# Layer norms of a graph network: the variance as one number per node on partitions, spread over the features by products with the unit matrix

### Which function is being tuned?

```python
def _layernorm(x, axis=-1, eps=1e-05):
    m = jnp.mean(x, axis=axis, keepdims=True)
    v = jnp.var(x, axis=axis, keepdims=True)
    return (x - m) / jnp.sqrt(v + eps)
...
x = _layernorm(x + _L0_gnn_ref(x, ...))
x = _layernorm(x + _L1_gnn_ref(x, ...))
x = _layernorm(x + _L2_gnn_ref(x, ...))
x = _layernorm(x + _L3_gnn_ref(x, ...))
# inside _L3_gnn_ref
h = jax.nn.relu(x @ ip_w1 + ip_b1)            # 256 features
h = layer_norm(h, ip_ln_w, ip_ln_b)
h = h @ ip_w2 + ip_b2                         # 128 features
h = jnp.clip(jax.nn.relu(layer_norm(h, pn_w, pn_b)), -10.0, 10.0)
g = gat_conv(h, ...) + h
g = jax.nn.elu(layer_norm(jnp.clip(g, -10.0, 10.0), n1_w, n1_b))
g2 = gat_conv(g, ...) + g
return jax.nn.elu(layer_norm(jnp.clip(g2, -10.0, 10.0), n2_w, n2_b))
```

### Which lines change?

The means, the subtraction and the squares stay. The average of the squares now has the squares as the stationary matrix, one block of 128 nodes at a time, and a single column of 1/128 as the moving one: the result is one column per block, 25 columns in all, with nodes on partitions. Root and reciprocal work on these 128 x 25 numbers. A further product for each block, with the block's column of `rstd` broadcast to 128 x 128 as the stationary matrix and the unit matrix as the moving one, puts each node's factor on all 128 partitions of PSUM, from where VectorE multiplies. Root and reciprocal wait for all seven chunks of squares. Nine semaphores of the setup are merged into one (`setup`, counted up to 9), with the same order of events.

```diff
+        spread = rings[:, 2 * RING * P - 2 * BUCKETS:2 * RING * P]
+        root, rstd = spread[:, 0:BUCKETS], spread[:, BUCKETS:2 * BUCKETS]
+        var_ps = ps[:, 8 * 512 - BUCKETS:8 * 512]
...
             def norm(xs, n):      # TensorE
 
                 avg = ones[:, 0:P] if len(xs) == 1 else ones[:, P:2 * P]
-                for part, sem in ((0, "norm_mean"), (1, "norm_var")):
-                    for c, (a, b) in enumerate(CHUNKS):
-                        if part:
-                            pe.wait_ge(S("norm_sq"), norm_chunk(n, c))
-                        for k, pair in enumerate(xs):
-                            last = pe.matmul(ps[:, a:b], avg, pair[part][:, a:b], start=(k == 0),
-                                             stop=(k == len(xs) - 1))
-                        last.then_inc(S(sem), 1)
+                for a, b in CHUNKS:
+                    for k, (x, q) in enumerate(xs):
+                        last = pe.matmul(ps[:, a:b], avg, x[:, a:b], start=(k == 0), stop=(k == len(xs) - 1))
+                    last.then_inc(S("norm_mean"), 1)
+                for c, (a, b) in enumerate(CHUNKS):
+                    pe.wait_ge(S("norm_sq"), norm_chunk(n, c))
+                    for j in range(a // P, b // P):
+                        for k, (x, q) in enumerate(xs):
+                            last = pe.matmul(var_ps[:, j:j + 1], q[:, j * P:(j + 1) * P], avg[:, 0:1], start=(k == 0),
+                                             stop=(k == len(xs) - 1), skip_group_check=True)
+                last.then_inc(S("norm_var"), 1)
+                pe.wait_ge(S("norm_rstd"), n)
+                for a, b in CHUNKS:
+                    for j in range(a // P, b // P):
+                        last = pe.matmul(ps[:, j * P:(j + 1) * P], rstd[:, j:j + 1].to_broadcast([P, P]), ident, start=True,
+                                         stop=True, skip_group_check=True)
+                    last.then_inc(S("norm_scale"), 1)
...
             def norm(xs, n):      # ScalarE
...
-                for c, (a, b) in enumerate(CHUNKS):
-                    act.wait_ge(S("norm_var"), norm_chunk(n, c))
-                    nc.scalar.activation(xs[0][1][:, a:b], ps[:, a:b], ACT.Sqrt, bias=eps[:]).then_inc(S("norm_std"), 1)
+                act.wait_ge(S("norm_var"), n)
+                nc.scalar.activation(root, var_ps, ACT.Sqrt, bias=eps[:]).then_inc(S("norm_root"), 1)
...
             def norm(xs, n, ready=None):      # VectorE
...
-                rstd = xs[0][1]
+                dve.wait_ge(S("norm_root"), n)
+                vec.reciprocal(rstd, root).then_inc(S("norm_rstd"), 1)
                 for c, (a, b) in enumerate(CHUNKS):
-                    dve.wait_ge(S("norm_std"), norm_chunk(n, c))
-                    link(vec.reciprocal(rstd[:, a:b], rstd[:, a:b]))
+                    dve.wait_ge(S("norm_scale"), norm_chunk(n, c))
                     for x, q in xs:
-                        last = vec.tensor_tensor(x[:, a:b], x[:, a:b], rstd[:, a:b], ALU.mult)
+                        last = vec.tensor_tensor(x[:, a:b], x[:, a:b], ps[:, a:b], ALU.mult)
```

More of the change, by code:

```diff
@@ L363, in _ @@
                 sp.dma_start(tw_d[r].rearrange("(p j) -> p j", p=P), row).then_inc(S("tw_out"), 16)
-            sp.wait_ge(S("rowptr_ready"), 1)
+            sp.wait_ge(S("setup"), 3)
             sp.dma_start(rp_d[0:NP].rearrange("(b p) -> p b", p=P), rowptr).then_inc(S("node_out"), 16)
@@ L371, in _ @@
                  .unsqueeze(0).to_broadcast([P, BUCKETS - 1]), "rp_in")
-            sp.wait_ge(S("items_ready"), 1)
+            sp.wait_ge(S("setup"), 6)
             for r in range(2):
@@ L379, in _ @@
             load(first_tiles, item_d[1:2, 0:ITEMS_RUN], "item_in")
-            sp.wait_ge(S("nodevec_ready"), 1)
-            sp.wait_ge(S("slots_free"), 1)
+            sp.wait_ge(S("setup"), 5)
+            sp.wait_ge(S("setup"), 8)
             sp.dma_start(nodevec_d[0].rearrange("(b p) -> p b", p=P), invdeg).then_inc(S("node_out"), 16)
@@ L522, in gather @@
                 pool.indirect_dma_start(dst, None, table, bass.IndirectOffsetOnAxis(index, 0)).then_inc(S(sem), 16)
-            pool.wait_ge(S("rowsel_ready"), 1)
+            pool.wait_ge(S("setup"), 2)
             for b in range(BUCKETS):
                 gather(G[2][:, b * P:(b + 1) * P].bitcast(I32), io["dst_rows"], rowsel[:, b:b + 1], "ptr_rows")
-            pool.wait_ge(S("items_ready"), 1)
+            pool.wait_ge(S("setup"), 6)
             for c in range(IBLK):
@@ L755, in _ @@
             pe.wait_ge(S("loads"), 16 * LOADS)
-            pe.wait_ge(S("keep_last"), 1)
+            pe.wait_ge(S("setup"), 1)
             pe.transpose(side[0:8, 0:P], small[:, 32:40], ident).then_inc(S("setup_ps"), 1)
@@ L764, in _ @@
             pe.wait_ge(S("tw_prep"), 3)
-            pe.wait_ge(S("item_f32"), 1)
+            pe.wait_ge(S("setup"), 7)
             for k in range(2):
@@ L771, in _ @@
             last.then_inc(S("itemsT"), 1)
-            pe.wait_ge(S("itemsT_used"), 1)
+            pe.wait_ge(S("setup"), 9)
             pe.wait_ge(S("item_in"), 32)
@@ L1052, in _ @@
             nc.scalar.activation(t_var, t_var, ACT.Sqrt, bias=eps[:]).then_inc(S("tw_std"), 1)
-            act.wait_ge(S("deg"), 1)
+            act.wait_ge(S("setup"), 4)
             nc.scalar.activation(dinv, deg, ACT.Sqrt, bias=1.0).then_inc(S("sqrt_deg"), 1)
             act.sem_inc(S("count_zeroed"), 1)
-            act.wait_ge(S("items_ready"), 1)
+            act.wait_ge(S("setup"), 6)
             def unpack(b):
@@ L1294, in _ @@
             link(vec.tensor_tensor_scan(still[:], keep[:], keep[:], 1.0, ALU.mult, ALU.mult))
-            vec.tensor_copy(small[:, 32:40], still[:, RUN - 1:RUN].to_broadcast([P, 8])).then_inc(S("keep_last"), 1)
+            vec.tensor_copy(small[:, 32:40], still[:, RUN - 1:RUN].to_broadcast([P, 8])).then_inc(S("setup"), 1)
             dve.wait_ge(S("setup_ps"), 1)
@@ L1305, in _ @@
             link(vec.tensor_scalar(cnt, cnt, 1.0, 0.0, ALU.subtract, ALU.max))
-            vec.tensor_copy(rowsel, cnt).then_inc(S("rowsel_ready"), 1)
+            vec.tensor_copy(rowsel, cnt).then_inc(S("setup"), 1)
             dve.wait_ge(S("setup_ps"), 2)
@@ L1336, in _ @@
             link(vec.tensor_reduce(deg, cut(G[3], P), AX, ALU.add))
-            vec.scalar_tensor_tensor(rowptr, cnt, float(P), deg, ALU.mult, ALU.add).then_inc(S("rowptr_ready"), 1)
-            dve.wait_ge(S("rowptr_ready"), 1)
+            vec.scalar_tensor_tensor(rowptr, cnt, float(P), deg, ALU.mult, ALU.add).then_inc(S("setup"), 1)
+            dve.wait_ge(S("setup"), 3)
             dve.wait_ge(S("rp_in"), 32)
-            vec.tensor_tensor(deg, nextptr, rowptr, ALU.subtract).then_inc(S("deg"), 1)
-            dve.wait_ge(S("deg"), 1)
+            vec.tensor_tensor(deg, nextptr, rowptr, ALU.subtract).then_inc(S("setup"), 1)
+            dve.wait_ge(S("setup"), 4)
             link(vec.tensor_scalar(invdeg, deg, 1.0, None, ALU.max))
@@ L1351, in _ @@
             dve.wait_ge(S("sqrt_deg"), 1)
-            vec.reciprocal(dinv, dinv).then_inc(S("nodevec_ready"), 1)
+            vec.reciprocal(dinv, dinv).then_inc(S("setup"), 1)
             th = thresh[:, 0:BUCKETS - 1]
@@ L1367, in _ @@
             link(vec.tensor_copy(item_i[:, 0:IBLK], item_b))
-            vec.tensor_copy(item_i[:, IBLK:2 * IBLK], item_t).then_inc(S("items_ready"), 1)
+            vec.tensor_copy(item_i[:, IBLK:2 * IBLK], item_t).then_inc(S("setup"), 1)
             link(vec.tensor_scalar(item_off, item_n, float(ITEMS - 1), FAR, ALU.is_gt, ALU.mult))
@@ L1375, in _ @@
             vec.tensor_tensor(cut(G[3][:, 0:IPAD], P), cut(G[3][:, 0:IPAD], P), wide(item_off, P),
-                              ALU.subtract).then_inc(S("item_f32"), 1)
-            dve.wait_ge(S("item_f32"), 1)
-            dve.sem_inc(S("slots_free"), 1)
+                              ALU.subtract).then_inc(S("setup"), 1)
+            dve.wait_ge(S("setup"), 7)
+            dve.sem_inc(S("setup"), 1)
             dve.wait_ge(S("itemsT"), 1)
@@ L1381, in _ @@
             vec.tensor_copy(src_f, ps[:, 1024:1024 + IPAD])
-            vec.tensor_copy(srcI[:], ps[:, 1024:1024 + IPAD]).then_inc(S("itemsT_used"), 1)
-            dve.wait_ge(S("itemsT_used"), 1)
+            vec.tensor_copy(srcI[:], ps[:, 1024:1024 + IPAD]).then_inc(S("setup"), 1)
+            dve.wait_ge(S("setup"), 9)
             dve.wait_ge(S("iotas"), 4)
```

### Where does the old version spend its time?

The page is one execution under the profiler, slowest core; times in us unless marked ns, Lnnn a source line. Parts: engine busy times, 40 slices in busy tenths (PEclk is TensorE's granted clock), DMA queues, the critical chain, the costliest instruction groups (busy, mean ns, idle before and its releaser), DMA issues.

```text
span 5944.0 us, 103480 instructions
## 1 busy us (share of the span) xinstructions
PE 3866.3 (65%) x25633; PEld 2898.7 (49%) x25634; DVE 3344.3 (56%) x7153; ACT 1075.4 (18%) x1976; POOL 2722.9 (46%) x2691
## 2 busy tenths in 40 slices
PE   0777669799689999999965551046664551066653
PEld 0666654355366666676642550035553551055542
DVE  4878860301366666676665895334445893444436
ACT  0334340101033333333311210000001220000001
POOL 2000000000056666565620677777771677777770
PEclk9999989899899999999987665556666665566656
DMA  3000000000111111111100555256662454466661
GB/s 51 22 0 0 0 0 1 12 1 1 46 44 45 45 47 46 45 49 44 46 19 23 106 108 159 72 160 183 192 194 66 101 107 107 130 166 192 190 176 38
DMA packets 514123, 451.16 MB, mean 76 GB/s; under 512 B 164803, under 2 KB 420291, under 8 KB 511334
## 3 DMA queue, kind: packets, MB, share of 16 engines
q0 software_dynamic: 86864, 172.48, 12.1%
q1 hardware_dynamic: 347958, 139.70, 9.1%
q10 hardware_dynamic: 79200, 137.73, 7.4%
HBM read 312.33 MB, written 137.31 MB: 76 GB/s over the span
## 4 chain that ended last, share of the span: by engine, by line
PE 41%; POOL 29%; issue 14%; DVE 9%; DMA 3%; ACT 2%; DVEq 2%; SPq 0%; POOLq 0%; ACTq 0%
POOL mem L522 26%; PE ps L717 8%; PE ps L707 7%; PE ps L881 5%; PE ps L899 3%; PE ps L864 3%; PE ps L855 3%; PE ps L906 3%; DVE mem L1514 3%; PE ps L917 2%; PE ps L610 2%; POOL gat L522 2%; PE ps L636 1%; DVE rings L1401 1%; POOL seg_d L587 1%
## 5 line engine op out<-in xcount | busy, mean ns | idle before, releaser
L522 POOL DMA_INDIRECT mem<-tab,srcI x1616 | 1652.9, 1023 | 893.0 <-issue 488.0
L522 POOL DMA_INDIRECT rings<-tab,idx_ring x832 | 841.3, 1011 | 579.3 <-DVE idx_ring L1441 343.6
L675 PE MATMUL ps<-rings 128*128 128x128 f32 x3328 | 775.5, 405 | 452.7 <-DVE rings L1492 381.5
L675 PEld LDWEIGHTS ps<-rings 128*128 128x128 f32 x3328 | 664.9, 297 | 563.3 <-issue 563.1
L1477 DVE TENSOR_TENSOR rings<-iota,dloc 128x512 f32<-128x512 f32 x624 | 429.4, 689 | 652.3 <-PE ps L675 643.9
L522 POOL DMA_INDIRECT mem<-in_ea_rows,item_i x7 | 6.6, 945 | 1459.7 <-DVEq L1562 1457.9
L707 PE MATMUL ps<-rings,mem 128*128 128x128 bf16 x7488 | 500.0, 230 | 209.6 <-DVE rings L1401 146.4
L707 PEld LDWEIGHTS ps<-rings,mem 128*128 128x128 bf16 x7488 | 461.3, 104 | 248.4 <-DVE rings L1401 179.7
L1399 DVE TENSOR_SCALAR mem<-mem 128x1152 bf16<-128x1152 f16 x832 | 429.7, 516 | 133.9 <-PE ps L707 126.9
L717 PE MATMUL ps<-mem 128*128 128x512 fp8e4 (+1 forms) x2450 | 482.9, 360 | 23.4 <-ACT mem L1096 14.5
L881 PE MATMUL ps<-mem,rings 128*128 128x256 f32 x1664 | 399.0, 383 | 2.5 <-DVE mem L1620 2.5
(11 more groups left out here) (302 smaller groups left out, 5723.3 us busy)
## 6 DMA issues: line engine op xcount, KB each, us to landing
rows_d<-mem SPq DMA_DIRECT2D x404, 256.0 KB
rings<-rows_d ACTq DMA_DIRECT2D x376, 256.0 KB
mem<-tab,srcI POOLq DMA_INDIRECT x1616
mem<-in_ea10T SPq DMA_DIRECT2D x832, 5.0 KB
rings<-tab,idx_ring POOLq DMA_INDIRECT x832
rings<-rows_d ACTq DMA_DIRECT2D x160, 64.0 KB
run<-mem ACTq DMA_DIRECT2D x4, 1612.0 KB, 6.5
mem<-seg_d ACTq DMA_DIRECT2D x2, 3224.0 KB, 11.3
```

Of the source, the lines that this page charges most:

```text
L522: pool.indirect_dma_start(dst, None, table, bass.IndirectOffsetOnAxis(index, 0)).then_inc(S(sem), 16)
L675: return pe.matmul(ps[:, bass.ds(place, P)], hot[:, u * P:(u + 1) * P], rows[:, u * P:(u + 1) * P], start=False, stop=False, skip_group_ch ...
```

### What were the times without the change?

| | before |
|---|---|
| median of 3 runs | 5940.86 us |
| profiled execution, its own time | 5945.83 us |
| its span in the trace | 5944.0 us |
| TensorE matmuls busy | 3866.3 us (65%) |
| VectorE busy | 3344.3 us (56%) |
| ScalarE busy | 1075.4 us (18%) |
| GpSimd busy | 2722.9 us (46%) |
| mean granted TensorE clock | 0.78 |

### What did the forecast say?

VectorE's reciprocals were taken to set each norm's pace while TensorE waits. Gains of 54 us in six norms, 3 in norm 4 and 3 at norm 8 summed to 60, giving 5881 us, 5860 to 5910 in 8 cases of 10.

### What happened to the run time?

Change in run time: -1.6%.

| | before | changed |
|---|---|---|
| median | 5940.57 us (6 runs) | 5846.89 us (6 runs, 5841.52 to 5854.91) |
| ratio, 95% interval | | 0.9844 (0.9831 to 0.9856) |
| repeated, other executions | 5944.02 us (15 runs) | 5854.40 us (4 runs), 0.9849 (0.9834 to 0.9864) |
| span of the profiled execution | 5944.0 us | 5842.1 us; second trace 5853.4 us |
| VectorE busy | 3344.3 us | 3182.8 us |

The change takes 93.7 us off the first pair of medians and 89.6 us off the second. In the kernel after, L636 is the product for the means, L1520 the subtraction, L1050 the square, L642 the variance product, L1053 the root, L1523 the reciprocal, L648 the spreading product and L1527 the multiply.

What follows compares the result with a forecast made beforehand.

Steps and rivals of the forecast that it cites:

- the narrow products: Variance and spreading products of each norm on TensorE: each set of 50 instructions was to take 7.6 to 10.5 us.
- the norm at the kernel's end: Norm 8, with transposes and stores behind it: a gain of 3 us, the stores coming in a bunch behind the spreading.
- what lies outside the norms: Stretches between the norms: the sum of 60 us gave them no term.
- a gain of 9 us a norm: Likeliest gain in each of six norms, within a range of 5.5 to 11.5 us.
- The 10.5: Slow price in us of 50 narrow instructions in a norm, from attention products needing 21.0 us for 100.
- The 7.6: Fast price in us of 50 narrow instructions in a norm, from the convolution's pace with 25 one-block products.
- the 5865 us of my forecast: Whole kernel: time nearer 5865 us if TensorE runs at its higher clock through both sets of products.
- 54: Gain in us expected from six norms together, all but norms 4 and 8.
- my sum for one norm: Variance products' tail, root, reciprocal, hand-offs, spreading and last multiply: 14.5 to 20.5 us in place of 25.8.
- Norm 4, with its two tiles: Twice the variance products, 15 to 21 us, and two multiplies a chunk: a gain of about 3 us.
- The slower side: Small products in each norm don't overlap their weight loads, 355 ns an instruction: about 6005 us; slower had chance 0.03.
- The lower bound of 5860 us: Whole kernel: fast end of the range 5860 to 5910 us, expected in 8 cases of 10.

### Why the prediction missed

I forecast 5881 us, 5860 to 5910, and measured were 5846.89 us. The direction and the mechanism hold: the 128 x 3200 reciprocals set the length of each norm. Left out of the old kernel alone, they gave 166.7 us back (5939.12 to 5772.38 us); put back alone into the changed kernel they brought it from 5846.89 to 6007.11 us. That is the main cause of the measured gain: root and reciprocal on 25 columns take VectorE's 21.0 us a norm off the path, 0.31 us remain, and two sets of narrow products on TensorE take the place, 7.03 and 7.30 us in norm 1. They had to be taken together: with the wide reciprocals left in, the new order of products was 68 us slower than the kernel before.

What failed are the sizes of three terms of the sum: the narrow products, priced too high; the norm at the kernel's end, counted at 3 us; and what lies outside the norms, put at nothing without a reason. All err on one side.

- **The pace of the narrow products, taken too slow.** I let each set of 50 instructions cost 7.6 to 10.5 us and took a gain of 9 us a norm as likeliest. The 10.5 came from the attention products at 0.21 us an instruction. The window over those attention products in the trace before has the granted clock beside the pace (stretch, busy us of each engine with its instructions, granted clock, DMA share, GB/s); its second line is the convolution behind norm 1, from which the 7.6 us came. Under it are the windows of norm 1 of the changed kernel: the first mean products, the variance products, the spreading, and the convolution behind it:

```profile
4602.10:4612.90 10.80, 10.80 (x51) 10.80 (x52) 0.00 (x0) 0.00 (x0) 0.00 (x0) 0.50 0.00 0
1171.30:1178.90 7.60, 7.57 (x50) 7.38 (x50) 3.67 (x6) 2.85 (x5) 0.00 (x0) 0.76 0.02 4
```

```profile
1132.00:1136.80 4.80, 4.80 (x6) 2.13 (x7) 1.38 (x2) 0.94 (x2) 0.00 (x0) 0.50 0.00 0
1140.00:1147.00 7.00, 7.00 (x52) 6.94 (x50) 0.86 (x2) 1.30 (x3) 0.00 (x0) 0.78 0.01 2
1147.80:1155.00 7.20, 7.20 (x50) 7.05 (x50) 3.59 (x6) 0.00 (x0) 0.00 (x0) 0.79 0.00 0
1156.00:1161.80 5.80, 5.80 (x50) 5.61 (x50) 3.64 (x6) 2.82 (x5) 0.00 (x0) 1.00 0.01 3
```

  About fifty instructions take 10.8 us at clock 0.50, 7.6 at 0.76, 7.0 to 7.2 at 0.78 to 0.79 and 5.8 at 1.00. The 10.5 was indeed the price at the lower level. The 7.6, which I used for TensorE at its higher clock through both sets (the 5865 us of my forecast), was the price at a mixture of the two levels; at the higher one it is 5.8. That is the step that failed most. The attention products begin after TensorE has stood idle for 2.9 us behind a dense product; a norm's variance products follow its mean products without a gap, which run at 0.50 in their first 5 us and in half the time from then on (a chunk every 0.86 us in place of 1.71). Over both traces of the changed kernel a variance set of 50 took 6.6 to 8.0 us and a spreading set 7.3 to 8.8: at the fast end of my range and beyond it, without the full clock. I hold the trace of the kernel before against the first of the changed kernel, and that of the kernel with only its setup semaphores merged against the second: norms 1, 2, 3, 5, 6 and 7 gave 71.6 us in the first pair and 67.5 in the second, not 54. (The parts of my sum for one norm add to 14.4 to 20.3 us, not 14.5 to 20.5; that changes nothing.)

  The Trainium skill (TensorE: Matmul & The Clock Gate, section "LDWEIGHTS (loading the stationary operand)") puts a weight load at its columns divided by 1.2 in nanoseconds, 107 for 128 columns, independent of the rows. As an estimate from that page 50 instructions that only wait for weights take 5.3 us. The trace has 5.8 us at clock 1.00, close to it, and 10.8 at 0.50: here the pace followed the granted clock, and the measurement decides.

- **Norm 4, with its two tiles.** I said 3 us; it gave 4.3 us in one trace and 1.4 in the other. Its variance products, 16.4 and 19.3 us, lay in the 15 to 21 us that I had set.

- **Norm 8 and the stores, counted at 3 us.** The norm shrank by 12.9 us and the end behind it grew only from 3.4 to 7.0 us, so 9.3 us were gained (9.0 in the second pair). I had taken the stores' 20.8 us for a length of their own. It was the pace of the reciprocals: each chunk's copy and store followed its multiply, about every 4 us, as the timeline of the kernel before has it; in the changed kernel all seven are issued in 4.0 us.

```profile
5920.76 0.58 ACT L1266 COPY mem<-ps 128x512 f32<-128x512 f32 x1 [2.24 <-PE ps L1028]
...
5924.69 0.59 ACT L1266 COPY mem<-ps 128x512 f32<-128x512 f32 x1 [3.34 <-PE ps L1028]
```

- **Outside the norms, counted at 0.** The stretch between norms 3 and 4 became 2.9 and 2.5 us shorter. Its first 14 dense instructions took 8.52 us before, where TensorE had stood idle for 23.4 us, and 5.64 us in the changed kernel, where it had stood idle for 0.8. With the old norms and nothing but unread products that kept TensorE busy to the norm's end they took 5.64 us as well, and the stretch 19.0 us: this part is the clock. Two more stretches, between norms 5 and 6 and between 6 and 7, came out shorter by 9 us together on average, but they differ by 5 and 7 us between two executions of one and the same kernel, and the second was anywhere in 1264.5 to 1273.1 us in six kernels without the change or with wide reciprocals. So these can't be ascribed to the change. What of the 90 to 94 us goes beyond the 80 to 88 that the norms, the end and that stretch show stays open.

- **The slower side**, to which I gave 0.03, was that narrow products would not overlap with their weight loads, at 0.355 us an instruction. They did overlap: in norm 1 it is 0.14 us from one to the next, although the mean of one is 284 ns in the groups by line. That mean is a duration, not a pace. The 0.355 us of the attention products was one as well, and their 21.0 us busy for 100 instructions said so.

Summed up: 54 became some 70 us, 3 became 1.4 to 4.3 in norm 4, 3 became 9 at the end, and up to ten microseconds outside the norms are not settled. The lower bound of 5860 us allowed for the pace of 7.6 us a set, but beside it stood the small figures for norm 8 and for what lies outside the norms.

### What carries over to other kernels?

When a chain of elementwise work runs on values that are the same on all partitions, compute them once, one per row with rows on partitions, and spread them with a product; but price the products against what they replace: here 168 us of reciprocals went, and with the narrow products the norms are some 79 us longer than the same norms without any reciprocal. Take the pace of small products from a row whose granted clock is that of the place where they will stand, and divide the busy time of a set by its number of instructions rather than reading the mean of one. When a stage has been drawn out by a slow engine, the queue behind it shows that engine's pace, not its own.

### What did the runs show of the hardware?

- A float32 reciprocal on VectorE takes 3347 ns for 512 columns and 946 for 128, 6.25 ns a column; the multiply of the same shape takes 691 and 291, 1.04 ns a column. A column is six times as dear. The Trainium skill (VectorE: DVE Perf Modes, section "First, the fixed hardware budget") says that the reciprocal repeats divide steps in the pipe, with a repeat count of 8. That it is dearer than a multiply agrees with the trace; by how much is taken from the rows, six times a column. With 25 columns it took 314 ns; at 6.25 ns a column 156 of them are the columns', so about half is a fixed part.
- Weights that are one column broadcast to 128 (a step of 0) load no slower than others: 50 instructions of spreading took 7.30 us at clock 0.79, and 50 of the convolution in the kernel before, of the same shape with ordinary weights, 7.61 at 0.76.
- A product with one moving column costs nearly as much as one with 128: 66.7 us busy for 450 instructions against 61.6 for 400, 0.148 and 0.154 us. In norm 1 the weight loads were busy for 7.05 us and the one-column products for 7.03, which fits a pace that the loads set; no run here takes the two apart.
- A higher clock at the start of a stage may not last to its end. Behind norm 1 the first products took 5.85 us in place of 7.61 in three kernels (the changed one, the old one without reciprocals and the old one with unread products up to the norm's end), yet norm 2 began no sooner after norm 1: 383.3, 382.0 and 385.3 us, against 382.5. In the last of the three the windows of 100 us behind norm 1 have clocks 1.00, 0.94 and 0.97, before 0.98, 0.96 and 0.99: what was won first was given back later in the stage. Why, no run here shows. In the short stretch between norms 3 and 4 the gain stayed, 19.0 us in place of 22.0.
